# The layer norm of a coupled attention moved to ScalarE, and one copy moved in ScalarE's order

## The edit

The norm itself goes from VectorE to ScalarE, as one activation that computes `rstd * y + offset`. VectorE adds one small operation, the negated mean, and GpSimd one, `offset = -mean * rstd`, behind the power. In ScalarE's order the norm of batch b-2 stands behind `turned_tanh` and in front of `evacuate(b, 2)`. Besides, `copy_columns(b - 1)` goes from behind the tanh of batch b+1 to in front of it. VectorE's `statistics` now waits for the norm of the batch before, because ScalarE reads `y`.

```diff
             def root(b):
                 pool.wait_ge(var_ready, b + 1)
-                pool.tensor_tensor(rstd[:], var[:], half[:], ALU.pow).then_inc(rstd_ready, 1)
+                pool.tensor_tensor(rstd[:], var[:], half[:], ALU.pow).then_inc(root_ready, 1)
+                pool.wait_ge(root_ready, b + 1)
+                pool.tensor_tensor(offset[:], minus_mean[:], rstd[:], ALU.mult).then_inc(rstd_ready, 1)
...
+            def normalise(b):
+                act.wait_ge(rstd_ready, b + 1)
+                wait(act, x_stored, b)
+                nc.scalar.activation(xn[:], y[:], ACT.Identity, bias=offset[:], scale=rstd[:]).then_inc(xn_ready, 1)
...
                 evacuate(b, 0)
                 exponent(b, 1)
+                if before:
+                    copy_columns(b - 1)
                 if not last:
                     tanh(b + 1, 1 - parity)
 
-                if before:
-                    copy_columns(b - 1)
                 evacuate(b, 1)
                 exponent(b, 2)
                 if not last:
                     turned_tanh(b + 1, 1 - parity)
 
+                if before == 2:
+                    normalise(b - 2)
                 evacuate(b, 2)
                 if before == 2:
                     copy_normed(b - 2)
...
             copy_output(B - 2)
             copy_columns(B - 1)
+            normalise(B - 2)
             copy_normed(B - 2)
             copy_output(B - 1)
+            normalise(B - 1)
             copy_normed(B - 1)
...
             def statistics(b, ch):
+                wait(dve, xn_ready, b)
...
                 ch.link(nc.vector.bn_aggr(mv[:], st[:]))
+                nc.vector.tensor_scalar_mul(minus_mean[:], mv[:, 0:1], -1.0)
                 nc.vector.tensor_scalar_add(var[:], mv[:, 1:2], EPS).then_inc(var_ready, 1)
-
-            def normalise(b):
-                dve.wait_ge(rstd_ready, b + 1)
-                wait(dve, x_stored, b)
-                nc.vector.tensor_scalar(xn[:], y[:], mv[:, 0:1], rstd[:], ALU.subtract, ALU.mult).then_inc(xn_ready, 1)
...
                 shift(b, 2, ch)
-                if before == 2:
-                    normalise(b - 2)
                 if before:
                     divide(b - 1, ch)
```

More of the change, by code:

```diff
@@ L1041, in stage_coupled_attention @@
         rstd = s.sb("rstd", [T, 1])
+        minus_mean, offset = s.sb("minus_mean", [T, 1]), s.sb("offset", [T, 1])
         xn = s.sb("xn", [T, D])
@@ L1056, in stage_coupled_attention @@
             s.sem(n) for n in ("xn_ready", "xt_done", "xt_ready", "chain", "qk_ready"))
+        root_ready = s.sem("root_ready")
         CHAIN = G + 5
@@ L1450, in _ @@
             statistics(B - 2, ch)
-            normalise(B - 2)
             divide(B - 1, ch)
             statistics(B - 1, ch)
-            normalise(B - 1)
 def split_tokens(nc, act, dve, xt, xh, xl, high_ready, low_ready):
```

## The program it belongs to

```python
Q = split_heads(x @ Wq.T + bq); K = split_heads(x @ Wk.T + bk); V = split_heads(x @ Wv.T + bv)
attn_scores = einsum('bhid,bhjd->bhij', Q, K) / sqrt(D)
QJ = einsum('bhid,hde->bhie', tanh(Q), J_attn)
attn_scores = attn_scores + lambda_attn * einsum('bhie,bhje->bhij', QJ, tanh(K))
out = einsum('bhij,bhjd->bhid', softmax(attn_scores), V)
x = layernorm(x + (merge_heads(out) @ Wo.T + bo))      # (y - mean) / sqrt(var + eps)
```

## Where the time went without the edit

| | before |
|---|---|
| median of three runs | 2426.63 us |
| the profiled execution: time, span | 2421.81 us, 2420.1 us |
| busy share of the span: PE, DVE, ACT, POOL | 91%, 71%, 54%, 22% |
| a stretch of 190 us in the stage's middle: PE, DVE, ACT, POOL busy | 170.50, 146.52, 115.57, 59.21 us |
| granted TensorE clock in that stretch | 0.99 |
| last rows of the stage: last `xt` copy starts | 1150.53 us |

### Its profile

One profiled execution on the slowest core, in us unless ns is written; L12 is line 12 of the kernel. 1 busy time (PEld: TensorE's weight loads), 2 busy tenths in 40 slices (PEclk: granted clock), 3 DMA queues, 4 the chain that ended last, 5 costly groups with the idle time before them and its releaser, 6 DMA issues. The chain is left out here.

```text
span 2420.1 us, 48619 instructions
## 1 busy us (share of the span) xinstructions
PE 2193.5 (91%) x15771; PEld 1848.5 (76%) x15771; DVE 1728.7 (71%) x4285; ACT 1317.8 (54%) x3188; POOL 521.3 (22%) x423
## 2 busy tenths in 40 slices
PE   7789999869999977988799999789999999999995
PEld 5578778748999965665677887678888888888884
DVE  2467777776888764776577777677776777768564
ACT  3257777755666634665577777444444444444441
POOL 3200000021111062232100000023333333333333
PEclk9889999989999998999899999999999999999998
DMA  4066667324667521000556665123322323233222
GB/s 117 4 148 134 127 122 140 81 67 127 221 206 213 169 63 36 0 0 0 141 129 125 142 130 119 56 89 96 95 86 100 105 82 109 93 93 94 70 77 69
DMA packets 201756, 246.50 MB, mean 102 GB/s; under 512 B 58482, under 2 KB 176707, under 8 KB 201603
## 3 DMA queue, kind: packets, MB, share of 16 engines
q1 hardware_dynamic: 198050, 235.37, 37.2%
q0 software_dynamic: 3552, 9.18, 1.3%
HBM read 202.95 MB, written 41.55 MB: 101 GB/s over the span
## 5 line engine op out<-in xcount | busy, mean ns | idle before, releaser
L843 ACT ACTIVATE cross_pr<-cross_sc,cross_mn 112x375 f32<-112x375 f32 x512 | 311.0, 608 | 189.2 <-DVE cross_mn L939 181.0
L2400 POOL TENSOR_TENSOR switch_gl<-switch_gb,switch_gh 128x896 fp32r<-128x896 f32 x128 | 271.0, 2117 | 574.3 <-ACT switch_gh L2581 574.3
L939 DVE CUSTOM_DVE_ANT_0 cross_sc<-cross_ps,cross_masked 112x375 f32<-112x375 f32 x512 | 272.8, 544 | 86.9 <-PE cross_ps L728 75.1
L736 PE MATMUL cross_ps<-all_ident,cross_pr 112*125 112x112 f32 x1536 | 255.9, 275 | 29.9 <-DVE cross_pt L946 28.8
L2637 DVE SCALAR_TENSOR_TENSOR switch_vt<-switch_ps,switch_chosen,switch_vt 112x128 f32<-112x128 f32 x512 | 144.0, 344 | 190.9 <-PE switch_ps L106 186.3
L736 PEld LDWEIGHTS cross_ps<-all_ident,cross_pr 112*125 112x125 f32 x1536 | 232.6, 189 | 51.3 <-DVE cross_pt L946 32.4
L728 PE MATMUL cross_ps<-cross_k,cross_q 96*112 96x376 f32 x512 | 215.0, 421 | 15.0 <-DMA cross_k<-cross_k_dram 11.5
L104 PE MATMUL switch_ps<-switch_vw,switchgates_xh 128*112 128x512 f32 x512 | 209.0, 408 | 4.9 <-ACT switch_vt L2560 4.9
L104 PE MATMUL switch_ps<-switch_gh,switch_ow 128*128 128x448 f32 x512 | 192.5, 376 | 18.4 <-POOL switch_gl L2400 17.2
L106 PE MATMUL switch_ps<-switch_vw,switchgates_xl 128*112 128x512 f32 x512 | 202.4, 395 | 0.0
L105 PE MATMUL switch_ps<-switch_vw,switchgates_xh 128*112 128x512 f32 x512 | 201.8, 394 | 0.0
(11 more groups left out here) (398 smaller groups left out, 5734.4 us busy)
## 6 DMA issues: line engine op xcount, KB each, us to landing
switch_gb<-switch_gt_rows SPq DMA_DIRECT2D x128, 448.0 KB, 3.6
experts_w_raw<-in_L_ffn_w_dram SPq DMA_DIRECT2D x42, 1024.0 KB, 5.5
cross_k<-cross_k_dram SPq DMA_DIRECT2D x96, 375.0 KB, 8.1
cross_k_dram<-cross_ks SPq DMA_DIRECT2D x32, 750.0 KB, 4.7
all_place<-in_ctx_dram SPq DMA_DIRECT2D x32, 375.0 KB
cross_q<-cross_q_dram SPq DMA_DIRECT2D x192, 56.0 KB, 4.4
all_place<-in_L_ffn_v_w_dram SPq DMA_DIRECT2D x16, 512.0 KB, 6.2
all_place<-in_L_ffn_o_w_dram SPq DMA_DIRECT2D x8, 1024.0 KB, 7.5
```

The lines of the kernel that those rows point to most:

```text
L736: last = nc.tensor.transpose(ps[0:KP, TURNED + h % 2, t * T:(t + 1) * T], pr[:, h % NB, t * KP:(t + 1) * KP], ident[0:T, 0:T])
L843: nc.scalar.activation(pr[:, h % NB, :], sc[:, h % NB, :], ACT.Exp, bias=mn[parity][:, h:h + 1], scale=-1.0, accum_out=rs[parity][:, h:h + ...
L939: nc.vector.tensor_tensor_reduce(out=sc[:, h % NB, :], in0=ps[0:T, SCORES + h % 2, 0:S2], in1=mask_of[:], scale=-0.25, scalar=3e38, op0=AL ...
L2400: pool.tensor_tensor(gl[u % 2][:], gb[u % RING][:], gh[u % 2][:].bitcast(F32), ALU.subtract)\
```

## On the chip

New time over old: 0.9983, so close to no change.

The changed kernel takes 2420.39 us, the median of 20 runs (2415.19 to 2423.45), beside 2424.31 us for 20 runs of the kernel before on the same chip (2418.87 to 2428.71). The ratio is 0.9983 with a 95% interval of 0.9977 to 0.9989: 4.1 us faster, between 2.7 and 5.6 us.

The account below looks back on a forecast made before the run. The prediction took one loop through masked keys and norm to bound each batch, with ScalarE's scaled tanh capping the gain: 3.5 to 4 us over fourteen batches, 0.9 back at the end, net about 3 off 2426.6, so 2423.6 us (2418 to 2428.5).

Parts of the forecast that it names:

- the tail: Behind the last batch: two norms lie open, each about 0.45 us later for offset and negated mean, 0.9 us back.
- TensorE's part from the values to the end of the next queries and keys: TensorE's run from the values to the next queries and keys, said to stay about 4 us.
- the cap: On ScalarE the norm stands behind turned_tanh, so xn comes only 0.25 to 0.3 us earlier a batch.
- the named loop: Queries and keys, tanh, masked keys, rstd, norm, xn's turning, xt copy, values: 13.18 us; alone it would gain about 0.55.
- The norm on ScalarE: The norm as a ScalarE activation, put at 0.4 us against 1.76 on VectorE.
- the copy on the loop: Copy of result columns, now ahead of tanh, said to put 0.55 us onto the loop.
- the sum by the scaled tanh: turned_tanh starts near 1030.7, not 1031.25, and takes 0.90 us; xn comes at about 31.95, not 32.24.
- 14 batches with a norm: Steady-state gain counted over fourteen batches: 3.5 to 4 us.
- The forecast of the other side: GpSimd's offset costs over 0.5 us, xn comes 0.15 to 0.4 later a batch: 2430 to 2433 us; slower: 0.11.

## Afterwards

### Why the prediction was right, and where its sum was off

The prediction was 2423.6 us with 2418 to 2428.5, likeliest within 0.2%, some 3 us below before. Measured were 2420.39 us and a ratio of 0.9983 (0.9977 to 0.9989), 4.1 us below the runs of before on the same chip. Of the 3.2 us between forecast and median, 2.3 is that the kernel before itself read 2424.31 us there and not 2426.63.

The main cause: in the kernel before, two loops of nearly equal length close each batch at ScalarE's copy to `xt`, which frees the PSUM bank of the next values, and the change shortens both at once. They share the way from the values over VectorE's bias addition to the tanh of the keys. Behind it, one runs over GpSimd's masked keys and power to VectorE's norm, which took 1.76 us because GpSimd's second masked-keys product (1.68 us) started just ahead of it. The other runs over ScalarE's copy of the result columns, for which TensorE waited 1.30 us, and over TensorE's work behind it to the turned probabilities that ScalarE copies just ahead of `xt`.

Each loop shortened alone brought nothing. The norm's move alone made the kernel slower (2432.68 us beside 2423.26, a period of 13.57 us a batch against 13.18). The column copy alone did too (2426.28 us beside 2423.26, period 13.585). GpSimd's second product moved behind its store, which cuts the norm to 0.41 us, changed nothing (2423.44 us beside 2423.26, period 13.17). The change, with the norm's move and the column copy together, gave 12.945. With GpSimd's product and the column copy moved and the norm still on VectorE, the kernel took 2409.57 us beside 2425.11, with a period of 12.33.

In the two profiles the change's stage is 5.2 us shorter: 3.1 from the 13 steady periods and 2.6 from batches 0 and 1, less 0.46 in the tail behind the last values. The column copy alone gives those 2.6 (28.96 us against 31.61).

- **One of the two loops was named.** The prediction put the period down to a single loop, from queries and keys over tanh, masked keys, rstd and norm to the copy to `xt`. That loop is there: the column copy alone lengthens it, and the period rose by 0.40 us. But the norm cut by 1.35 us alone lowered the period by 0.01, so a second loop is as long. The prediction had that one, through the column copy and TensorE, only as the reason why the scaled tanh would start earlier. What the two share, TensorE's part from the values to the end of the next queries and keys, stayed as forecast: 4.05 us before (1033.32 to VectorE's next bias at 1037.37) and after (1031.52 to 1035.57).
- **The gain was capped where the prediction put the cap.** It said that the norm behind the scaled tanh on ScalarE would bring 0.25 to 0.3 us a batch and not the 0.55 of the named loop alone. It was 0.24. The offset was ready at 1029.54, the norm started at 1029.85, when the scaled tanh let ScalarE go. With the scaled tanh put behind the norm, ScalarE idled 0.56 us for the offset, and the period fell to 12.83.
- **Two terms of the loop were mis-sized, in opposite directions.** The norm on ScalarE was put at 0.4 us from a copy's row and took 0.59; the copy on the loop was put at 0.55 and cost 0.42 (the first masked keys start 4.49 us behind VectorE's bias addition after, 4.07 before). In the sum by the scaled tanh the 0.19 us by which the norm was put too low were half made up by luck: ScalarE started the norm 0.80 us behind the scaled tanh's start, not 0.90. So `xn` came 0.21 us earlier in the batch, with 0.29 forecast. The Trainium skill, in "ScalarE: Activation LUTs", section "What ACT_TABLE_LOAD costs", gives 186 ns plus 0.833 ns an element for an activation with immediate scale and bias, and about 93 ns more for each per-partition operand. For 256 elements with both from per-partition operands that makes an estimate of 0.585 us; the row shows 0.59.
- **Batch 1 was left out of the sum.** The prediction counted 14 batches with a norm and nothing for the start, but batches 0 and 1 together gained 2.6 us from the column copy. Of this, 1.7 us is the columns turned earlier (949.39 less 944.20 before, 949.74 less 946.29 after, counted from the second scores). The other 0.9 lies behind it, where the granted clock was 0.69 and not 1.00. In all three profiles with the copy behind the tanh the clock fell there, in none of the four with the copy in front. That the slower clock makes the 0.9 is argued from the longer products there (1.20 and 1.70 us against 0.70 and 0.92); no run changed the clock by itself.
- **The tail was put at 0.9 us and cost 0.46.** From the variance to `xn` each of the two open norms takes about 1.67 us and not 1.22, which is the 0.9. But TensorE turned the last columns in 0.60 us and not 1.06, at a granted clock of 1.00 and not 0.50, and gave back as much. The prediction had nothing on this. With the norm's move alone, the columns took 1.06 us and the tail cost 1.09.
- **The forecast of the other side did not come.** A GpSimd offset of over 0.5 us would have made the change slower; it took 0.19 us, with 0.08 between power and offset.

So the forecast of some 3 us lies close to the measured 4.1 in part by luck. The cap was right, but the steady batches gave 3.1 us in the profiles and not 3.5 to 4, the tail took half of what was forecast, and 2.6 us came from a place that the sum did not have.

That GpSimd's product stretches the norm was read as "beside"; the runs make it a cause. With the product moved behind the store the norm took 0.41 us in all 16 batches. The Trainium skill, in "SBUF — State Buffer", section "Who interferes with whom", states that VectorE in a two-port mode, which `tensor_scalar` can enter, and GpSimd contend for a shared pair of ports, which the one that issues first holds for its whole instruction. The trace agrees: in the kernel with the copy alone the norm, a `tensor_scalar`, starts 0.06 us behind the product and ends 0.14 us after its end. In which mode the norm ran, no row says.

The profiles' stages agree with the timed runs: -5.2 us for the change, +6.2 for the norm alone, +2.0 for the copy alone, 0.0 for the moved product, -13.4 for moved product and copy, each inside the interval of its timed ratio. What stays open is which path sets the 12.33 us that a batch takes with the product and the copy moved.

### What to carry to other kernels

Where an edit to a loop brings nothing, look for a second path of the same length before dropping it: here one edit alone was worth 0.0 us, another cost 3 us, and together they gave 15. An operation whose rows show one long and one short duration (1.76 and 0.41 us for the same shape) may be held by something beside it; moving that neighbour tests it, and can be cheaper than moving the operation. When work goes to an engine with idle time, look at what stands in front of it in that engine's order: the norm's offset was ready 0.31 us before the scaled tanh let the norm start.

### What the runs showed of the hardware that was not expected

An activation of 112x256 with both scale and bias from per-partition operands took 0.59 us, longer than ScalarE's copy of 128x448 at 0.51 to 0.53; a tanh of 64x224 without them took 0.39. A VectorE norm of 112x256 took 0.41 us alone and 1.76 us when a GpSimd product of 1.68 us started 0.06 us ahead of it. TensorE's granted clock fell to a mean of 0.69 over 5.5 us of batch 1, behind a wait of 1.59 us; in the steady batches of the kernel with the moved product, with a wait of 1.29 us in each, it stayed at 1.00. With one ScalarE copy earlier in its order the clock did not fall there; 0.9 us of the 2.6 gained in the first batches lie in that stretch.
